# A new program order on four engines, new PSUM banks and six added waits in a fused attention and feed-forward kernel

### What does this kernel compute?

```python
x = x + cross_attention(layernorm(x), ctx)      # 16 heads of 32; layernorm of q and k in each head
#   ctx_out = softmax(q k^T / sqrt(32)) v  over 345 tokens
#           + softmax(q kd^T / sqrt(32)) vd over 16 tokens;   result = ctx_out @ Wo + bo
x = x + ffn(layernorm(x))
#   bitlinear(x, w): rmsnorm(x), quantised to int8 levels by the row's largest magnitude,
#                    times w rounded to -1, 0, 1 by the mean of |w|
#   h = silu(bitlinear(x, w1)) * bitlinear(x, w2)   # 512 -> 1408
#   ffn = bitlinear(h, w3)                          # 1408 -> 512
```

### What was edited?

The functions stay as they are but for the waits below. The order of the calls changes on PE, ACT, DVE and POOL (not in the DMA queue), and with it the PSUM bank of most calls, the last number. The explicit waits between PE's calls follow from the new order and banks; there are 65 more lines of them. Six waits are added where the old order had kept the data right by itself: POOL on the constants (in two places), PE on `y_high`/`y_low` for every batch's `project_v`, PE's `up` on `t_ready` for the second weight too, ACT's `affine_q` on the scaled norm weights, `copy_t` on `gate_done`, DVE's `high_y` on `k_done`.

```diff
             def x_norm(t):
+                if t == 0:
+                    pool.wait_ge(const_ready, 7)
                 pool.wait_ge(x_var, t + 1)
 ...
             def rsqrt_dca():
+                pool.wait_ge(const_ready, 7)
 ...
             def project_v(b, c, k):
+                if c == 0:
+                    pe.wait_ge(y_high, b + 1)
+                    pe.wait_ge(y_low, b + 1)
 ...
             def up(t, n, w, done, k):
-                if n == 0 and w == 0:
+                if n == 0:
                     pe.wait_ge(t_ready, t + 1)
 ...
             def affine_q(t, k):
+                if t == 0:
+                    act.wait_ge(norm_scaled, 1)
 ...
             def copy_t(t, k):
+                need(act, gate_done, 3 * (t - 1))
 ...
             def high_y(b):
+                need(dve, k_done, CH * (b - 1))
```

PE, from its start to the first scores of batch 0, the old list and the new one (waits between calls left out on both sides):

```diff
-            warm_up(7, 8)
-            turn_bias(4)
-            spread_bias(4)
-            warm_up(7, 4)
-            project_k(0, 0, 3)
-            project_k(0, 1, 0)
-            turn_x(0, 7)
-            project_k(0, 2, 2)
-            project_dca_k(4)
-            project_q(0, 1)
-            centre_dca_k(3)
-            project_v(0, 0, 7)
-            project_v(0, 1, 4)
-            project_v(0, 2, 6)
-            turn_k(0, 0, 2)
-            project_k(1, 0, 5)
-            project_k(1, 1, 1)
-            turn_k(0, 1, 0)
-            turn_k(0, 2, 5)
-            project_dca_v(2)
-            turn_dca(3)
-            turn_q(0, 0)
-            turn_x(1, 5)
-            project_k(1, 2, 2)
-            scores(0, 0, 0, 6)
+            warm_up(0, 8)
+            turn_bias(1)
+            spread_bias(2)
+            project_k(0, 0, 0)
+            turn_x(0, 1)
+            project_k(0, 1, 2)
+            project_k(0, 2, 0)
+            project_dca_k(2)
+            project_q(0, 0)
+            warm_up(1, 4)
+            centre_dca_k(3)
+            project_v(0, 0, 0)
+            project_v(0, 1, 1)
+            turn_k(0, 0, 0)
+            project_v(0, 2, 2)
+            project_k(1, 0, 0)
+            turn_k(0, 1, 1)
+            turn_k(0, 2, 4)
+            project_dca_v(5)
+            project_k(1, 1, 1)
+            turn_x(1, 0)
+            turn_q(0, 2)
+            turn_dca(3)
+            project_v(1, 0, 4)
+            scores(0, 0, 0, 6)
```

PE and DVE at the end (waits left out):

```diff
 # PE
-            gate(3, 2, 4)
-            lift(3, 2, 0)
-            down(1, 0, 2)
-            down(1, 1, 2)
-            down(1, 2, 2)
-            turn_h(2, 0, 1)
-            turn_h(2, 1, 6)
-            turn_h(2, 2, 4)
-            down(2, 0, 5)
-            down(2, 1, 5)
-            down(2, 2, 5)
-            turn_h(3, 0, 6)
-            turn_h(3, 1, 1)
-            turn_h(3, 2, 7)
-            down(3, 0, 3)
-            down(3, 1, 3)
-            down(3, 2, 3)
+            turn_h(1, 2, 0)
+            down(1, 1, 1)
+            gate(3, 2, 0)
+            down(1, 2, 1)
+            turn_h(2, 0, 3)
+            lift(3, 2, 4)
+            turn_h(2, 1, 0)
+            turn_h(2, 2, 5)
+            down(2, 0, 3)
+            down(2, 1, 3)
+            down(2, 2, 3)
+            turn_h(3, 0, 0)
+            turn_h(3, 1, 2)
+            down(3, 0, 1)
+            turn_h(3, 2, 0)
+            down(3, 1, 1)
+            down(3, 2, 1)
 # DVE
-            hidden(3, 0, 7)
-            hidden(3, 1, 5)
-            z_scale(2)
-            gate_up(3, 2, 4)
-            hidden(3, 2, 0)
-            z_max(3, 0)
-            z_dequantise(0)
-            z_spread(2)
-            z_max(3, 1)
-            z_max(3, 2)
-            z_scale(3)
+            z_scale(2)
+            gate_up(3, 0, 0)
+            gate_up(3, 1, 3)
+            hidden(3, 0, 4)
+            z_max(3, 0)
+            hidden(3, 1, 5)
+            z_max(3, 1)
+            gate_up(3, 2, 0)
+            z_dequantise(0)
+            hidden(3, 2, 4)
+            z_max(3, 2)
+            z_scale(3)
```

More of the change, by code:

```diff
@@ L800, in _ @@
[L800 to L808, removed]
+            project_v(1, 0, 4)
+            scores(0, 0, 0, 6)
+            pe.wait_ge(k_biased, 5)
+            scores(0, 0, 1, 1)
+            pe.wait_ge(dkt_full, 1)
+            turn_x(2, 3)
+            pe.wait_ge(xt_low, 2)
@@ new lines, in _ @@
+            pe.wait_ge(xt_high, 2)
+            project_q(1, 0)
+            pe.wait_ge(s_max, 1)
+            pe.wait_ge(p_exp, 2)
+            scores(0, 1, 0, 6)
+            pe.wait_ge(v_copied, 4)
+            project_v(1, 1, 4)
+            pe.wait_ge(q_biased, 2)
+            project_k(1, 2, 0)
+            pe.wait_ge(s_max, 2)
+            pe.wait_ge(p_exp, 3)
+            turn_p(0, 0, 0, 1)
+            pe.wait_ge(v_copied, 5)
+            pe.wait_ge(dv_copied, 1)
+            scores(0, 1, 1, 4)
@@ new lines, in _ @@
+            pe.wait_ge(s_max, 3)
+            pe.wait_ge(p_exp, 6)
+            scores(0, 2, 0, 6)
+            project_k(2, 0, 2)
+            pe.wait_ge(k_biased, 6)
+            turn_p(0, 0, 1, 0)
+            pe.wait_ge(pt_copied, 1)
+            turn_p(0, 0, 2, 1)
+            pe.wait_ge(xt_low, 3)
+            pe.wait_ge(xt_high, 3)
+            turn_k(1, 0, 3)
+            pe.wait_ge(s_max, 4)
+            pe.wait_ge(p_exp, 7)
+            project_v(1, 2, 4)
+            pe.wait_ge(pt_copied, 2)
@@ new lines, in _ @@
+            turn_p(0, 1, 0, 0)
+            pe.wait_ge(pt_copied, 3)
+            weigh(0, 1)
+            pe.wait_ge(k_biased, 7)
+            turn_p(0, 1, 1, 2)
+            pe.wait_ge(kt_full, 4)
+            project_k(2, 1, 3)
+            pe.wait_ge(pt_copied, 4)
+            pe.wait_ge(w_sum, 1)
+            scores(0, 2, 1, 0)
+            pe.wait_ge(v_copied, 6)
+            scores(0, 3, 0, 4)
+            pe.wait_ge(s_max, 5)
+            pe.wait_ge(p_exp, 9)
+            turn_k(1, 1, 6)
@@ new lines, in _ @@
+            pe.wait_ge(pt_copied, 5)
+            turn_p(0, 1, 2, 2)
+            pe.wait_ge(p_exp, 10)
+            project_q(2, 7)
+            pe.wait_ge(s_max, 6)
+            pe.wait_ge(p_exp, 11)
+            turn_k(1, 2, 0)
+            pe.wait_ge(k_biased, 8)
+            turn_q(1, 3)
+            pe.wait_ge(p_exp, 12)
+            project_k(2, 2, 1)
+            pe.wait_ge(s_max, 7)
+            pe.wait_ge(p_exp, 14)
+            scores(0, 3, 1, 4)
+            pe.wait_ge(pt_copied, 6)
@@ L855, in _ @@
-            turn_p(1, 0, 2, 7)
-            pe.wait_ge(pt_copied, 13)
-            turn_k(2, 1, 6)
+            turn_k(2, 0, 3)
+            turn_p(0, 2, 1, 6)
+            pe.wait_ge(k_biased, 9)
+            turn_p(0, 2, 2, 1)
+            pe.wait_ge(pt_copied, 7)
+            fold_bias(2)
+            pe.wait_ge(pt_copied, 9)
+            turn_x(3, 1)
+            pe.wait_ge(q_biased, 3)
+            scores(1, 0, 0, 6)
+            pe.wait_ge(s_max, 8)
+            pe.wait_ge(p_exp, 16)
+            scores(1, 0, 1, 4)
@@ new lines, in _ @@
+            context(0, 1, 0)
+            context(0, 2, 0)
+            pe.wait_ge(bo_ready, 1)
+            turn_p(0, 3, 0, 2)
+            pe.wait_ge(kt_full, 7)
+            project_k(3, 0, 3)
+            pe.wait_ge(pt_copied, 10)
+            turn_p(0, 3, 1, 2)
+            pe.wait_ge(s_max, 9)
+            pe.wait_ge(p_exp, 17)
+            turn_r(0, 6)
+            pe.wait_ge(xt_low, 4)
+            pe.wait_ge(xt_high, 4)
+            project_q(3, 1)
+            pe.wait_ge(pt_copied, 11)
@@ new lines, in _ @@
+            turn_p(0, 3, 2, 2)
+            pe.wait_ge(k_biased, 10)
+            turn_q(2, 3)
+            pe.wait_ge(s_max, 10)
+            pe.wait_ge(p_exp, 19)
+            turn_p(1, 0, 0, 4)
+            turn_p(1, 0, 1, 5)
+            pe.wait_ge(rt_copied, 1)
+            scores(1, 1, 0, 6)
+            pe.wait_ge(q_biased, 4)
+            pe.wait_ge(pt_copied, 12)
+            scores(1, 1, 1, 1)
+            pe.wait_ge(pt_copied, 13)
+            turn_d(0, 4)
+            pe.wait_ge(pt_copied, 14)
@@ L866, in _ @@
[L866 to L869, removed]
-            pe.wait_ge(pt_copied, 16)
-            project_k(3, 1, 5)
-            pe.wait_ge(p_exp, 26)
-            turn_p(1, 1, 2, 2)
+            scores(1, 2, 1, 6)
+            pe.wait_ge(s_max, 12)
+            pe.wait_ge(p_exp, 23)
+            project_v(2, 0, 1)
+            pe.wait_ge(ctx_normed, 1)
+            project_k(3, 1, 0)
+            pe.wait_ge(p_exp, 24)
@@ new lines, in _ @@
+            turn_p(1, 1, 0, 2)
+            pe.wait_ge(s_max, 13)
+            pe.wait_ge(p_exp, 25)
+            turn_k(2, 2, 4)
+            pe.wait_ge(k_biased, 11)
+            project_v(2, 1, 0)
+            pe.wait_ge(pt_copied, 16)
+            turn_p(1, 1, 1, 2)
+            pe.wait_ge(kt_full, 9)
+            scores(1, 3, 0, 3)
+            pe.wait_ge(s_max, 14)
+            pe.wait_ge(p_exp, 27)
+            scores(1, 3, 1, 5)
+            pe.wait_ge(v_copied, 7)
+            turn_p(1, 1, 2, 1)
@@ L874, in _ @@
             pe.wait_ge(pt_copied, 17)
-            project_v(2, 0, 4)
+            context(1, 0, 2)
```

(371 more changed lines are left out.)

834 lines of the change are left out of this document (278 added, 556 removed).

### Where does the old version spend its time?

One profiled execution on the slowest core, in us unless ns is written; L12 is line 12 of the kernel. 1 busy time (PEld: TensorE's weight loads), 2 busy tenths in 40 slices (PEclk: granted clock), 3 DMA queues, 4 the chain that ended last, 5 costly groups with the idle time before them and its releaser, 6 DMA issues.

```text
span 182.1 us, 3899 instructions; the slowest of 8 cores (179.9 to 182.1 us)
## 1 busy us (share of the span) xinstructions
PE 169.5 (93%) x1356; PEld 119.8 (66%) x1356; DVE 159.9 (88%) x357; ACT 155.0 (85%) x342; POOL 77.1 (42%) x54
## 2 busy tenths in 40 slices
PE   7897898799899998999999999999999999999990
PEld 7866576366666685776767776867567777666650
DVE  1589989999998999999999999987899999999941
ACT  3255158999999999999999999999999999788880
POOL 7010566799699236783762696005000002111110
PEclk9999999999999999999999999999999999999997
DMA  5898999620111305800000056610000000000033
GB/s 131 214 328 191 312 301 301 257 64 5 30 59 30 136 6 166 318 2 2 0 4 0 4 160 184 228 67 7 2 0 0 4 4 0 0 0 0 0 95 90
DMA packets 8404, 16.84 MB, mean 92 GB/s; under 512 B 2774, under 2 KB 3798, under 8 KB 8384
## 3 DMA queue, kind: packets, MB, share of 16 engines
q1 hardware_dynamic: 8380, 16.58, 29.9%
q10 hardware_dynamic: 4, 0.00, 0.0%
HBM read 15.63 MB, written 0.82 MB: 90 GB/s over the span
## 4 chain that ended last, share of the span: by engine, by line
PE 53%; DVE 20%; ACT 10%; issue 6%; DMA 4%; POOL 3%; ACTq 1%; SPq 0%; DVEq 0%
PE Z L511 12%; PE Z L690 11%; PE Z L642 7%; PE Z L635 7%; PE Z L714 4%; DMA Yf<-yT 4%; ACT Pb L1249 4%; PE Z L653 4%; ACT W L1128 3%; DVE nmax L1731 2%; DVE kvar L1713 2%; POOL kr L407 2%; DVE Kb L1721 2%; DVE Kb L1706 2%; PE Z L704 2%
## 5 line engine op out<-in xcount | busy, mean ns | idle before, releaser
L407 POOL TENSOR_TENSOR kr<-kvar,half 128x16 f32<-128x16 f32 (+1 forms) x9 | 29.1, 3237 | 15.5 <-DVE kvar L1715 15.3
L1249 ACT ACTIVATE Pb<-Z,nmax 100x345 f32<-100x345 f32 x64 | 34.9, 558 | 0.6 <-DVE nmax L1731 0.4
L1731 DVE TENSOR_REDUCE nmax<-Z 100x2 f32<-100x690 f32 x32 | 27.7, 866 | 0.0
L642 PEld LDWEIGHTS Z<-ident,Pb 100*128 100x128 f32 (+1 forms) x192 | 19.0, 147 | 7.9 <-issue 3.3
L642 PE MATMUL Z<-ident,Pb 100*128 100x100 f32 (+1 forms) x192 | 23.3, 254 | 0.2
L1263 ACT ACTIVATE PTs<-Z 128x400 f32<-128x400 f32 (+1 forms) x48 | 22.9, 515 | 0.1
L690 PE MATMUL Z<-W,XQT 128*100 128x512 fp8e4 (+1 forms) x96 | 21.7, 361 | 0.1
L635 PE MATMUL Z<-KT,QT 32*100 32x361 f32 x128 | 18.1, 499 | 0.0
L1128 ACT ACTIVATE W<-RAW,wscale 128x1408 int8<-128x1408 f32 x12 | 17.9, 1510 | 0.0
L1120 ACT ACTIVATE W<-RAW 128x1408 fp8e4<-128x1408 f32 x12 | 16.6, 1383 | 0.0
L690 PEld LDWEIGHTS Z<-W,XQT 128*100 128x100 bf16 x96 | 11.2, 124 | 6.2 <-issue 1.5
(11 more groups left out here) (201 smaller groups left out, 455.6 us busy)
## 6 DMA issues: line engine op xcount, KB each, us to landing
RAW<-w1r SPq DMA_DIRECT2D x4, 704.0 KB, 16.0
RAW<-w2r SPq DMA_DIRECT2D x4, 704.0 KB, 6.4
RAW<-w3r SPq DMA_DIRECT2D x4, 704.0 KB, 4.1
Yf<-yT SPq DMA_DIRECT2D x4, 361.0 KB, 8.1
wqf<-wq SPq DMA_DIRECT2D x2, 512.0 KB, 8.7
wof<-wo SPq DMA_DIRECT2D x1, 1024.0 KB, 11.9
XC<-x SPq DMA_DIRECT2D x4, 200.0 KB
out<-OUT SPq DMA_DIRECT2D x4, 200.0 KB
```

What stands on the lines that cost most here:

```text
L407: pool.tensor_tensor(dst, src, half[0:rows, 0:n], ALU.pow).then_inc(ready, 1)
L642: mm = pe.transpose(S[k][0:ROWS[c], j * S1:j * S1 + S1], Pb[0:S1, g % 2, j, c * P:c * P + ROWS[c]], ident[0:S1, 0:S1])
L1249: act.activation(Pb[0:S1, g % 2, j, :], S[k][0:S1, 0:MAIN], ACT.Exp, bias=nmax[b % 2][:, h:h + 1], accum_out=rsum[b % 2][:, h:h + 1]).then ...
L1731: dve.tensor_reduce(nmax[b % 2][:, h:h + 2], Z[0:S1, k:k + 2, 0:MAIN], X, ALU.max, negate=True).then_inc(s_max, 1)
```

### How fast was the old version?

| what | before |
|---|---|
| time, median of 3 runs | 185.21 us (184.77 to 185.23) |
| profiled execution, span of the slowest core | 182.1 us (cores 179.9 to 182.1) |
| PE busy | 169.5 us, 93%, 1356 matmuls |
| DVE busy | 159.9 us, 88%, 357 instructions |
| ACT busy | 155.0 us, 85%, 342 instructions |
| POOL busy | 77.1 us, 42% |
| granted TensorE clock, mean of that core | 0.995 |
| chain that ended last, by engine | PE 53%; DVE 20%; ACT 10%; issue 6%; DMA 4%; POOL 3% |

### What was predicted before the run?

PE and ACT were taken to bound the middle, leaving only idle time at the ends: 0.5 us at the start plus 1.0 at the end, less 0.3 for waits, gave 1.2 us won, 184.0 us, range 181.0 to 187.0.

### Faster or slower?

Run time went up by 3.0%.

| | before | after |
|---|---|---|
| time, median | 185.22 us (4 runs) | 190.19 us (4 runs, 189.36 to 190.78) |
| ratio to before, 95% interval | | 1.0305 [1.0265, 1.0344] |
| profiled execution, slowest core | 182.1 us | 189.0 us (cores 185.6 to 189.0) |
| PE, DVE, ACT, POOL busy | 169.5, 159.9, 155.0, 77.1 us | 173.0, 163.0, 154.9, 76.1 us |
| chain that ended last | PE 53%, DVE 20%, ACT 10%, issue 6% | PE 48%, DVE 31%, issue 10%, ACT 1% |

A forecast was written before the change was run, and what follows sets the result against it.

The forecast's parts named there:

- The middle has no slack: From 40 to 150 us PE is busy 108.00 and ACT 108.55 of 110 us; order only permutes work, nothing counted.
- The start wins 0.5 us: Before 40 us: the low part of the normed x and a normed K chunk come earlier for PE; 0.5 us won.
- The end wins 1.0 us: After 150 us: two of three last maxima leave the chain to the last quantisation, about 1.2 us; about 1.0 arrives.
- The 65 added waits on PE: On a nearly full PE, the added waits take back about 0.3 us of the gain.
- The strongest other side: Middle: closer bank reuse lets late ACT copies stop PE, 2.5 us, giving 186.5 us; slower by over 0.3% 0.34.

The follow-up runs named there:

- the old start: Changed kernel with the copy of the turned biases back ahead of Wk's second high part on ACT and four warming matmuls back on PE: 191.62 us.

### Why was the prediction wrong?

It forecast 184.0 us (181.0 to 187.0), 1.2 us faster; measured were 190.19 us against 185.22, a ratio of 1.0305 [1.0265, 1.0344]. The side and the range were wrong. Below, "the middle core's span" is the middle of the spans of the cores, over all executions.

**The main cause.** The new DVE order puts the norm of x of tile 2, a `tensor_scalar` from SBUF to SBUF, in front of the first row maxima, at the moment when GpSimd begins two subtractions of 128x1024 for the low part of Wo. It then takes 4.88 us instead of 0.55, on every core, and the first exponential starts at 43.2 instead of 40.3 us (middle of the cores). From there ACT is almost full, so the delay has nowhere to go. Moving that one line into the same place in the kernel before, which keeps its old banks and waits, took the middle core's span from 181.65 to 186.3 us (1.8 us of it behind the first exponential, where ACT then waited for PE). Moving the norm behind the maxima in the changed kernel took it from 186.8 to 183.45; putting a `pow` on GpSimd in place of the subtractions at that moment gave the norm its 0.55 us back and took it from 186.8 to 184.3. So getting the stall out of the way of the maxima gives back 3.35 of the changed kernel's loss of 5.15 us; the other 1.8 us are under "What remains". Behind the stall TensorE's granted clock fell, to a mean of 0.69 or 0.84 from 39 to 50 us against 1.00 before; what that adds to the price was not measured apart. The Trainium skill, SBUF — State Buffer, section "Who interferes with whom", states that such a `tensor_scalar` in its two-port mode and GpSimd shut each other out of a shared pair of ports for a whole instruction; by that rule the trace agrees, with 4.33 us more beside 4.67 us of subtractions. It does not agree for the `pow`: the norm started 0.07 us into one of 2.91 us and took 0.55 us, on all 8 cores, so which GpSimd instructions hold DVE is read here from the runs.

**Step by step.**

- The middle has no slack, and the change only permutes its work, so nothing is won or lost there. The first half held, and it is what made the loss last. The second half failed: a permutation changes which DVE and GpSimd operations meet, and their durations are not fixed. The prediction took every operation to keep its usual duration, and that is the step that failed. The trace of the kernel before could have warned of it: on its slowest core a `tensor_scalar` over 128x16 that usually takes 0.17 us took 2.16 at 18.62 us, inside another of GpSimd's subtractions. Apart from the stall, the stretch from the first exponential to the last also grew, from 100.1 to 102.95 us, where nothing was counted.
- The start wins 0.5 us, since two waits of PE, of 1.2 and 1.6 us, end earlier. The sign was wrong: 2.9 us were lost before the first exponential. The step looked at PE's waits, while the first exponential hung on DVE's list. With the stall out of the way the first exponential starts at 40.35 us, so the new start by itself wins nothing.
- The end wins 1.0 us, since two maxima run ahead of the last product. It failed too. With these maxima moved, and the last transposes and products interleaved, in the kernel before, the ratio was 0.9994 [0.9959, 1.003]. The moved maxima stay on the same full DVE and delay the product by nearly what they save. From the last exponential to the end the changed kernel is 0.85 us shorter, near the 1.0 us forecast, but by luck, as this edit doesn't make it so. One swish of 0.69 us on ACT that followed the last exponential now precedes it, which fits; no run shows that this is the reason.
- The 65 added waits on PE cost 0.3 us. No run isolated it.
- The strongest other side: closer bank reuse stops PE in the middle, 186.5 us. The direction was right and the mechanism not: of PE's idle time in the middle, 5.6 us against 2.0, 3.4 us are a wait for the stalled norm, and its waits for ACT there are 0.8 us in all, against 0.3. The stall appeared in full with the old banks.

**What remains.** With the norm behind the maxima the changed kernel is still 1.8 us slower per core, and 1.7 with the old start as well. From the first exponential to the last, ACT then waits some 2.2 us for late row maxima, against 0.4 to 0.7 before, and some 0.75 us for the centred q of tile 1, against none. That centring takes 1.72 to 1.76 us beside GpSimd's low part of y of batch 2, on every core, where before it took 1.21 us on four cores and its usual 0.69 on the others: such a meeting again. The moved swish adds its 0.69 us there and takes it off behind the last exponential. Why the row maxima come late no run took apart. Putting the turned bias earlier and four warming matmuls back cut PE's wait at the start on core 0 from 2.4 to 0.7 us and won nothing (ratio 1.0375 [1.029, 1.0459]).

### What carries over to other kernels?

When a change reorders DVE and GpSimd, list GpSimd's long elementwise operations and see which DVE operations now start inside them; a `tensor_scalar` from SBUF to SBUF, however small, may take the whole length of what it meets (2.88 us instead of 0.17 here), and an operation with two SBUF inputs grew as well (the centring of q, 1.76 instead of 0.69). Such meetings stand in the trace of the kernel before a change is made: compare the longest and the median duration of one instruction. Put only such DVE work there as was seen to run freely in the trace: reductions, statistics, reads from PSUM. And before counting a saving at the end, ask whether the engine that does the moved work is full there: the two maxima moved ahead of the last product on a full DVE delayed it by 1.2 us and won nothing.

### What did the runs show of the hardware?

- DVE had been waiting since 39.17 us when GpSimd's first subtraction ended near 41.4 us, and it still waited for the second, which stood right behind it. Two GpSimd operations back to back held it as one of 4.67 us.
- GpSimd's `pow` over 128x16 or 64x16 did not hold DVE: a norm of 0.55 us ran inside one of 2.91 us, and in the kernel before small `tensor_scalar`s of 0.17 us ran inside one of 3.29 us. Row maxima (0.87 us), copies out of PSUM (0.18 us) and statistics (0.69 us) ran at their usual length beside the subtractions.
- ACT's exponentials appear to grow where it runs without a gap, from 0.54 to 0.70 us, yet the distance between them stays. Core 2 of the changed kernel:

```profile
143.25 0.68 ACT L1322 ACTIVATE Pb<-Z,nmax 100x345 f32<-100x345 f32 x1
143.68 0.34 ACT L1322 ACTIVATION_READ_ACCUMULATOR Pb<-Z,nmax 100x1 f32 x1
143.78 0.68 ACT L1322 ACTIVATE Pb<-Z,nmax 100x345 f32<-100x345 f32 x1
```

Two starts are 0.53 us apart, and each record is 0.68 us long. So the larger mean of the slowest core (587 against 558 ns) is no loss by itself; the distance between starts tells.
